# A mixture-of-experts kernel: up weights rounded one block further ahead, three WKV units moved into the stage before, one scaling pass moved from VectorE to ScalarE

## The chip, the cores and the metric

One core of one Trainium2 chip. The metric is the device time of one execution in microseconds; less is better. Engines are PE (TensorE), DVE (VectorE), ACT (ScalarE), POOL (GpSimd) and SP (SyncE, which issues most DMAs).

## What is computed

`x` is (4, 512, 512). Two layers follow each other:

```python
x = x + ffn0(wkv0(x, k, k))      # k = fside_BxSxS_0
x = x + ffn1(wkv1(x, k, k))

def wkv(r, k, v, w, u, time_emb):     # for each channel, along the 512 tokens
    ek, ekv = exp(min(k, 30)), exp(min(k, 30)) * v
    nf, df = forward scans of ekv, ek:   a = a * decay + ekv
    nb, db = backward scans of the same
    euk = exp(min(u + k, 30))
    num, den = nf + nb - ekv + euk * v, df + db - ek + euk
    return sigmoid(r) * num / max(den, 1e-8) * (0.8 + 0.2 * tf)
```

`ffn0` has a gate that picks 2 of 16 experts for each token (512 -> 352 -> 512, SwiGLU) and a shared expert of width 704. `ffn1` is 512 -> 2048 -> 512 with ternary weights (`weight_quant`: the weight times the inverse of its mean magnitude, rounded, clipped to -1..1) and 8-bit activations. Only the ratio num / den of `wkv1`, with its factor, is needed before `x` of the second layer is known.

## The kernel before

Products of layer 0 are made from float32 values split in two: a rounded high part and the rest, the low part; three products (high x high, high x low, low x high) are summed. Splitting is ACT's (the rounding copy) and then POOL's or DVE's (the subtraction).

A **WKV unit** is one batch element and 128 channels; there are 16 for each layer. A unit is two clips (DVE), two exps (ACT), a product with k for each exp, four scans of 512 elements, two sums, a clamp, a reciprocal and a product that gives the ratio (DVE).

Each engine has its program written out by hand; the order of work is the order in the text, and engines wait for each other by semaphores. Barriers stand between three stages.

*First stage.* WKV of layer 0 (`mix_scans`, `mix_rest`), gate, and shared expert, four batch elements in turn. The shared expert's hidden layer has six slices of up to 128 channels; `up_half` and `down` on PE, `tanh(b, f)` and `h_hi(b, f)` (the high part) on ACT, `hidden(b, f)` on DVE, `h_lo(b, f)` (the low part) on POOL. In the tail, with the last batch element, DVE chooses experts and places rows (`choose`, `place_rows`, which ends with `winv`), and POOL issues 32 indirect DMAs (`scatter`), some before each `h_lo`, that lay the token rows in memory in order of experts.

*Second stage.* 47 blocks of 128 rows, each block with one expert. For block i PE turns the rows (`turn_x`), multiplies with the up weights (`up`, 24 products), turns the hidden layer of block i - 1 and multiplies block i - 2 with its down weights (`down`). ACT does `a_hi`, the tanh of the gate (`gatev`), `b_hi`, `evict`; DVE `a_lo`, `hidden`, `b_lo`. Weights of an expert are loaded raw into `rawu` and `rawd` (one buffer each), rounded by ACT (`split_up` four operations, `split_down` three) and subtracted by POOL into one of two sets. `more[i]` says that block i is the first of its expert and another expert follows: the next expert's up weights are rounded in body i on ACT, and its down weights in body i + 1.

Every three blocks are a period (`part` 0, 1, 2). In a period DVE also does one WKV unit of layer 1 (`early`, `late`, `finish`), and a piece (128 x 1024) of the ternary weights goes through two passes on DVE (the first in part 1 scales and clips from below, the second in part 2 clips from above and rounds) and one on ACT (`ternary`). Before the tanh in part 2, ACT waits for DVE's second pass (`rounded`).

*Third stage.* Rows are gathered and weighted, and layer 1's feed-forward runs over 16 tiles.

## Time and profile before

| | us |
|---|---|
| median of 3 runs | 1106.67 |
| lowest, highest | 1104.4, 1107.37 |
| the profiled execution's own time | 1107.81 |
| its span (first to last instruction) | 1106.1 |

The profile is of one execution. PE is busy 800.3 us of the span, DVE 918.0, ACT 524.1, POOL 454.2. A busy PE is not PE at its peak, since the ends of matmuls are modelled. Durations of neighbouring instructions on one engine overlap by up to 0.1 us; from start to start is the better measure of a series.

### The profile page before, as it was taken

How to read it: one execution, taken by the hardware profiler on the slowest of the kernel's cores; microseconds unless marked ns; L12 is line 12 of the kernel's file. 1: busy time of each engine (PE TensorE's matmuls, PEld its weight loads, DVE VectorE, ACT ScalarE, POOL GpSimd, SP SyncE). 2: the span in 40 equal slices, each digit the busy share in tenths (PEclk: the TensorE clock that was granted, in tenths of full speed). 3: DMA queues.
4: the chain of work that ended last, by engine and by line, in shares of the span. 5: the costliest groups of instructions: out<-in, count | busy, mean ns of one | idle time of the engine just before them, and what ended most of it. 6: DMA issues, size and time to landing. Idle time of an engine off the chain costs nothing. (4 is left out here: it accounts for less than half of the span.)

```text
span 1106.1 us, 15681 instructions
## 1 busy us (share of the span) xinstructions
PE 800.3 (72%) x3948; PEld 608.8 (55%) x3949; DVE 918.0 (83%) x979; ACT 524.1 (47%) x858; POOL 454.2 (41%) x352
## 2 busy tenths in 40 slices
PE   1036878898998469968877877989814777768764
PEld 1025656676775369867766866878712333333332
DVE  7998989999720399988979978999926999999885
ACT  3335632323121443444434443563314888888884
POOL 4763234414357560455065164461054544452210
PEclk9998889898998789979978988999966789998898
DMA  3327742310135844455554554662175334431111
GB/s 120 107 74 276 257 144 94 134 67 20 39 129 204 277 139 151 158 194 168 164 172 134 177 164 144 216 207 100 40 231 149 86 98 95 113 87 39 38 39 39
DMA packets 66243, 146.02 MB, mean 132 GB/s; under 512 B 7731, under 2 KB 7731, under 8 KB 65907
## 3 DMA queue, kind: packets, MB, share of 16 engines
q1 hardware_dynamic: 54422, 112.68, 31.1%
q0 software_dynamic: 9728, 25.17, 9.0%
q10 hardware_dynamic: 2016, 7.34, 2.1%
q8 instruction: 24, 0.39, 0.1%
q14 instruction: 53, 0.43, 0.1%
HBM read 103.75 MB, written 41.42 MB: 131 GB/s over the span
## 5 line engine op out<-in xcount | busy, mean ns | idle before, releaser
L1003 POOL TENSOR_TENSOR wul<-rawu,wuh 128x704 f32 (+1 forms) x64 | 113.9, 1811 | 169.9 <-ACT wuh L1044 169.9
L1237 PE MATMUL ps<-wuh,ah 128*128 x376 | 136.5, 363 | 42.2 <-POOL wul L1003 38.5
L1237 PE MATMUL ps<-wul,ah 128*128 x376 | 129.7, 345 | 0.0
L1237 PE MATMUL ps<-wuh,al 128*128 x376 | 129.4, 344 | 0.0
L777 PE MATMUL ps_u<-xh,s13h 128*128 128x512 f32 (+1 forms) x192 | 83.8, 437 | 38.9 <-DVE hf L613 20.3
L1237 PEld LDWEIGHTS ps<-wuh,ah 128*128 128x128 f32 x376 | 78.1, 208 | 50.5 <-issue 50.4
L1567 PE MATMUL ps_i<-wq,xqT 128*128 128x512 bf16 x256 | 75.6, 462 | 33.5 <-DVE pre L1514 32.4
L1069 ACT ACTIVATE gatev<-ps 128x352 f32<-128x352 f32 x47 | 21.8, 463 | 158.8 <-DVE piece L1164 80.7
L1007 POOL TENSOR_TENSOR wdl<-rawd,wdh 128x512 f32 (+3 forms) x48 | 66.1, 1405 | 44.7 <-ACT wdh L1050 44.7
L777 PE MATMUL ps_u<-xl,s13h 128*128 128x512 f32 (+1 forms) x192 | 80.7, 420 | 0.0
L777 PE MATMUL ps_u<-xh,s13l 128*128 128x512 f32 (+1 forms) x192 | 80.1, 417 | 0.0
L1237 PEld LDWEIGHTS ps<-wul,ah 128*128 128x128 f32 x376 | 78.8, 210 | 0.0
L1237 PEld LDWEIGHTS ps<-wuh,al 128*128 128x128 f32 x376 | 78.3, 208 | 0.0
L1610 PE MATMUL ps_z<-wq,hqT 128*128 128x512 bf16 x256 | 64.3, 409 | 12.6 <-ACT hqT L1404 12.6
L1567 PEld LDWEIGHTS ps_i<-wq,xqT 128*128 128x128 bf16 x256 | 28.0, 114 | 76.2 <-issue 58.7
L777 PEld LDWEIGHTS ps_u<-xh,s13h 128*128 128x128 f32 (+1 forms) x192 | 37.9, 198 | 54.1 <-DVE hf L613 35.4
L1250 PE MATMUL ps_o<-wdh,bh 128*128 x141 | 62.1, 440 | 5.1 <-DVE bl L1113 4.7
L406 POOL TENSOR_TENSOR hl<-hf,hh 128x512 fp32r<-128x512 f32 (+1 forms) x24 | 33.8, 1415 | 72.9 <-ACT hh L504 72.8
L1378 POOL TENSOR_TENSOR rstd<-msv,half 128x1 f32<-128x1 f32 x16 | 13.9, 869 | 109.6 <-ACT msv L1429 109.6
L1250 PE MATMUL ps_o<-wdl,bh 128*128 x141 | 57.8, 410 | 0.0
L1250 PE MATMUL ps_o<-wdh,bl 128*128 x141 | 57.5, 408 | 0.0
L757 PE MATMUL ps_t<-ident,mixed 128*128 128x128 f32 x64 | 11.9, 318 | 62.1 <-DVE mixed L217 62.1
(229 smaller groups left out, 2358.9 us busy)
## 6 DMA issues: line engine op xcount, KB each, us to landing
rawu<-w SPq DMA_DIRECT2D x64, 352.0 KB, 3.5
rows_in<-xslots SPq DMA_DIRECT2D x47, 256.0 KB, 3.0
yslots<-y_sb SPq DMA_DIRECT2D x47, 256.0 KB, 2.8
xslots<-zero SPq DMA_DIRECT2D x9, 1280.0 KB, 6.3
k_in<-kT SPq DMA_DIRECT2D x32, 256.0 KB, 3.2
rawd<-w SPq DMA_DIRECT2D x32, 256.0 KB, 3.7
piece<-wp SPq DMA_DIRECT2D x16, 512.0 KB, 4.5
raw<-wp ACTq DMA_DIRECT2D x14, 512.0 KB, 4.2
```

Source lines behind the costliest of these rows:

```text
L406: pool.tensor_tensor(hl[0:r, f], hf[0:r, f % 2], f32(hh[0:r, f]), ALU.subtract).then_inc(s["h_lo"], 1)
L757: last = pe.transpose(ps_t[:, t], m[:, t * P:(t + 1) * P], ident[:])
L777: last = pe.matmul(ps_u[0:r, f % 2, w], l_, r_[:, b % 2, c], start=(c == 0 and i == 0), stop=(c == CK - 1 and i == 2))
L1003: pool.tensor_tensor(buffer(wul, n, j), rawu[:, j], f32(buffer(wuh, n, j)), ALU.subtract).then_inc(s["pool_lo"], 1)
L1007: pool.tensor_tensor(buffer(wdl, n, j)[0:r], rawd[0:r, j], f32(buffer(wdh, n, j)[0:r]), ALU.subtract).then_inc(s["pool_lo"], 1)
L1069: act.activation(gatev[:], ps_1[:, p, 0:F], ACT.Tanh, scale=0.5).then_inc(s["tanh"], 1)
L1237: last = pe.matmul(ps[:, p, 0:F], l_[:, p, c], r_, start=(c == 0 and k == 0), stop=(c == CK - 1 and k == 2))
L1250: last = pe.matmul(ps_o[:], l_[0:r, p, f], r_, start=(f == 0 and k == 0), stop=(f == FT - 1 and k == 2))
L1378: pool.tensor_tensor(col(rstd, t), col(msv, t), half[:, 0:1], ALU.pow).then_inc(s["rstd"], 1)
L1567: pe.matmul(ps_i[:, n * C:(n + 1) * C], xqT[:, t % 2, c], w1q[:, 2 * c + n // 2, (n % 2) * C:(n % 2 + 1) * C], start=c == 0, stop=False)
L1610: last = pe.matmul(ps_z[:], hqT[:, k], w2q[:, k // 2, (k % 2) * C:(k % 2 + 1) * C], start=k == 0, stop=k == IK - 1)
```

## The change

- *One more block ahead.* An expert's up weights are rounded one block earlier: in body i ACT looks at `more[i + 1]`, right after `b_hi` and ahead of `evict`; in body 0 it does the rounds of blocks 0 and 1. SP loads for `more[i + 2]`, POOL subtracts in the same order. Down weights stay where they were; POOL's one counter becomes two.
- *Joined units.* Units 0 to 2 of the second WKV move to the first stage's tail, with their loads on SP, exps on ACT and all else on DVE, between the slices of the hidden layer. The second stage does the 13 that are left in periods 0 to 12; periods 13 to 15 have none.
- *Scaling.* ACT scales a piece and adds the rounding constant in one pass at the end of part 0; DVE clips both sides in one pass in part 1. ACT's wait for DVE moves from before the tanh to `ternary`.

```diff
+        EARLY = 3
...
+        def early_units(s, bufs, ps_d):
+            k_in, ev, uv, fw, bw = bufs[0], bufs[2][:, 0], bufs[3][:, 0], bufs[4], bufs[5]
+
+            def load_k1(sp, u):
+                if u >= 2:
+                    sp.wait_ge(s["l1_uv"], u - 1)
+                sp.dma_start(k_in[:, u % 2], kT[u // CK, u % CK]).then_inc(s[f"l1_k{u % 2}"], 16)
+
+            def exps1(act, u):
+                act.wait_ge(s["l1_clipped"], 2 * u + 1)
+                act.activation(ev[:, 1], ev[:, 1], ACT.Exp).then_inc(s["l1_exped"], 1)
+                act.wait_ge(s["l1_clipped"], 2 * u + 2)
+                act.activation(uv[:, 1], uv[:, 1], ACT.Exp).then_inc(s["l1_exped"], 1)
+
+            def clip1(dve, u):
+                dve.wait_ge(s[f"l1_k{u % 2}"], 16 * (u // 2 + 1))
+                wait(dve, s["l1_step"], 8 * (u - 1) + 6)
+                dve.tensor_scalar(ev[:, 1], k_in[:, u % 2], 30.0, None, ALU.min).then_inc(s["l1_clipped"], 1)
...
+            def scans1(dve, u):
...
+            def sums1(dve, u):
...
+            def ratio1(dve, u):
...
@@ first stage, sync @@
-                for b in range(B - 2, B):
-                    for t in range(TT):
-                        y_out(b, t)
+                y_out(B - 2, 0)
+                y_out(B - 2, 1)
+                sp.wait_ge(s["held"], 2)
+                load_k1(sp, 0)
+                load_k1(sp, 1)
...
+                load_k1(sp, 2)
+                for t in range(TT):
+                    y_out(B - 1, t)
@@ first stage, scalar @@
                 for t in range(TT):
                     evict(b - 1, t)
+                    if t == 2:
+                        exps1(act, 0)
                 h_hi(b, 0)
                 for f in range(1, SFT):
                     tanh(b, f)
                     h_hi(b, f)
+                    if f % 2 == 0:
+                        exps1(act, f // 2)
@@ first stage, vector @@
+                    dve.wait_ge(s["x_lo"], NUNIT)
+                    dve.tensor_copy(ps_d[:], decay1).then_inc(s["held"], 1)
+                    dve.wait_ge(s["held"], 2)
...
-                for f in range(1, SFT):
-                    hidden(b, f)
+                clip1(dve, 0)
+                scans1(dve, 0)
+                hidden(b, 1)
+                sums1(dve, 0)
+                hidden(b, 2)
+                ratio1(dve, 0)
+                clip1(dve, 1)
+                hidden(b, 3)
+                scans1(dve, 1)
+                hidden(b, 4)
+                sums1(dve, 1)
+                ratio1(dve, 1)
+                clip1(dve, 2)
+                hidden(b, 5)
+                scans1(dve, 2)
+                sums1(dve, 2)
+                ratio1(dve, 2)
@@ second stage @@
+            NV = NUNIT - EARLY
+            LOOPS = PER * NV // (2 * PER)
+
+            def has_unit(v):
+                return type(v) is not int or v < NV
@@ second stage, sync @@
                     if here:
                         when_more(sp, i, turn, down_weights)
                     if ahead:
-                        when_more(sp, i + 1, turn, up_weights)
+                        when_more(sp, i + 2, turn, up_weights)
@@ second stage, gpsimd @@
-                split(0, 0)
-                with pool.Fori(0, NBLK - 1) as i:
-                    when_more(pool, i, turn_after, split)
+                split_up(0, 0)
+                split_down(0, 0)
+                when_more(pool, 0, turn_after, split_up)
+                when_more(pool, 1, turn_after, split_up)
+                with pool.Fori(0, NBLK - 3) as i:
+                    when_more(pool, i + 2, turn_after, split_up)
+                    when_more(pool, i, turn_after, split_down)
+                for i in range(NBLK - 3, NBLK - 1):
+                    when_more(pool, i, turn_after, split_down)
@@ second stage, scalar @@
-                    if part == PER - 1:
-                        act.wait_ge(s["rounded"], u + 1)
                     act.wait_ge(s["up_done"], i + 2)
...
                         b_hi(i - 1, 1 - p)
+                    for k in ((at, at + 1) if is_first(i) else (at + 1,)) if ahead else ():
+                        follows, n = held[k]
+                        with act.If(follows > 0):
+                            split_up(n)
                     if type(i) is not int or i >= 2:
                         evict(i - 2, p)
...
-                    if not is_last(i):
-                        follows, n = held[at]
-                        with act.If(follows > 0):
-                            split_up(n)
+                    if part == 0:
+                        scaled(u, p)
                     if part == PER - 1:
                         ternary(u, part_parity(p, part))
-                        exps(u + 1)
+                        if has_unit(u + 1):
+                            exps(u + 1)
+
+                def scaled(m, p):
+                    act.wait_ge(s[f"w_in{p}"], 8 * (m - p) + 16)
+                    act.activation(piece[p][:], piece[p][:], ACT.Copy, bias=ROUND, scale=winv1[:, ds(m)]).then_inc(s["scaled"], 1)
 
                 def ternary(m, p):
+                    act.wait_ge(s["rounded"], m + 1)
@@ second stage, vector @@
-                        dve.wait_ge(s[f"w_in{p}"], 8 * (u - p) + 16)
-                        dve.tensor_scalar(piece[p][:], piece[p][:], winv1[:, ds(u)], -1.0, ALU.mult, ALU.max).then_inc(s["scaled"], 1)
-                    if part == 2:
                         dve.wait_ge(s["scaled"], u + 1)
-                        dve.tensor_scalar(piece[p][:], piece[p][:], 1.0, ROUND, ALU.min, ALU.add).then_inc(s["rounded"], 1)
-                        if type(u) is not int or u < NUNIT - 1:
-                            clip(u + 1, 1 - p)
+                        dve.tensor_scalar(piece[p][:], piece[p][:], ROUND - 1.0, ROUND + 1.0, ALU.max, ALU.min).then_inc(s["rounded"], 1)
+                    if part == 2 and has_unit(u + 1):
+                        clip(u + 1, 1 - p)
...
                 def late(u, p, part):
 
+                    if not has_unit(u):
+                        return
```

How it moves instructions. First, ACT in the first stage's tail, from the high part of slice 2 to that of slice 5 (`th` is the tanh, `hh` the high part). Before:

```order
L504 ACTIVATE hh<-hf 128x512
L497 ACTIVATE th<-ps_u 128x512
L504 ACTIVATE hh<-hf 128x512
L497 ACTIVATE th<-ps_u 128x512
L504 ACTIVATE hh<-hf 128x512
L497 ACTIVATE th<-ps_u 64x512
L504 ACTIVATE hh<-hf 64x512
```

With the change:

```order
L572 ACTIVATE hh<-hf 128x512
L316 ACTIVATE ev<-ev 128x512
L318 ACTIVATE uv<-uv 128x512
L565 ACTIVATE th<-ps_u 128x512
L572 ACTIVATE hh<-hf 128x512
L565 ACTIVATE th<-ps_u 128x512
L572 ACTIVATE hh<-hf 128x512
L316 ACTIVATE ev<-ev 128x512
L318 ACTIVATE uv<-uv 128x512
L565 ACTIVATE th<-ps_u 64x512
L572 ACTIVATE hh<-hf 64x512
```

The two exps of unit 1 now stand ahead of the tanh of slice 3, those of unit 2 ahead of the tanh of slice 5 (64 partitions).

Second, DVE in the same tail, behind the slice-1 pair, with the change (before, the pairs L681 and L685 followed each other with nothing between):

```order
L339 TENSOR_TENSOR uv<-uv,k_in 128x512
L341 SCALAR_TENSOR_TENSOR fw<-bw,decay,fw 128x2x511
L345 TENSOR_TENSOR fw<-fw,uv 128x1024
L681 SCALAR_TENSOR_TENSOR th<-th,ps_u 128x512
L685 SCALAR_TENSOR_TENSOR hf<-th,ps_u 128x512
L349 TENSOR_SCALAR fw<-fw 128x512
L351 RECIPROCAL fw<-fw 128x512
L353 SCALAR_TENSOR_TENSOR ratio<-fw,unit_out 128x512
L323 TENSOR_SCALAR ev<-k_in 128x512
L324 TENSOR_SCALAR uv<-k_in,unit_u 128x512
L681 SCALAR_TENSOR_TENSOR th<-th,ps_u 128x512
L685 SCALAR_TENSOR_TENSOR hf<-th,ps_u 128x512
```

The sums of unit 0 stand ahead of slice 2 and its ratio and the clips of unit 1 ahead of slice 3.

Third, ACT in the second stage, block 2. Before, up weights came after `evict` and the down weights:

```order
L1025 ACTIVATE ah<-ps_x 128x512
L1069 ACTIVATE gatev<-ps 128x352
L1031 ACTIVATE bh<-ps_h 128x384
L1039 ACTIVATE y_sb<-ps_o 128x512
L1076 COMPARE_AND_BRANCH
```

With the change (the branch leads to four rounding copies, of which the first is shown):

```order
L1127 ACTIVATE ah<-ps_x 128x512
L1171 ACTIVATE gatev<-ps 128x352
L1133 ACTIVATE bh<-ps_h 128x384
L1176 COMPARE_AND_BRANCH
L1145 ISA
L1146 ISA
L1146 ACTIVATE wuh<-rawu 128x704
```

The rounding of up weights (`wuh`) stands right behind `bh` and ahead of `evict`.

## Rows read from the trace of the kernel before

**Rows 1.** Chain of waits, its first piece: start us, length us, what

```profile
810.72 0.85 issue
```

**Rows 2.** Busy time of each engine in two stretches: from:to, length, engines

```profile
306.80:362.60 55.80, 50.11 (x194) 35.81 (x192) 6.88 (x11) 10.03 (x17) 33.29 (x33) 0.94 0.40 153
362.60:810.70 448.10, 356.75 (x1880) 319.43 (x1880) 397.51 (x431) 193.22 (x348) 179.43 (x112) 0.89 0.51 162
```

**Rows 3.** Timeline of ACT, second stage: start us, us, operation [idle before it]

```profile
406.11 0.46 ACT L1069 ACTIVATE gatev<-ps 128x352 f32<-128x352 f32 x1 [9.19 <-DVE piece L1164]
...
737.61 0.46 ACT L1069 ACTIVATE gatev<-ps 128x352 f32<-128x352 f32 x1 [7.30 <-DVE piece L1164]
...
767.90 0.47 ACT L1069 ACTIVATE gatev<-ps 128x352 f32<-128x352 f32 x1 [0.37 <-PE ps L1237]
...
774.60 0.47 ACT L1069 ACTIVATE gatev<-ps 128x352 f32<-128x352 f32 x1 [2.22 <-PE ps L1237]
...
794.34 0.47 ACT L1069 ACTIVATE gatev<-ps 128x352 f32<-128x352 f32 x1 [3.25 <-PE ps L1237]
```

**Rows 4.** Waits of DVE from 406 to 738: total us, times, longest

```profile
DVE al L1109 <- ACT ah L1025: 19.7, 9, 4.6
DVE gatev L1118 <- ACT gatev L1069: 5.7, 5, 1.6
```

**Rows 5.** Timeline of DVE, period without weight rounds

```profile
408.17 3.34 DVE L1187 RECIPROCAL fw<-fw 128x512 f32<-128x512 f32 x1
...
412.08 0.74 DVE L1143 SCALAR_TENSOR_TENSOR ratio<-fw,unit_out 128x512 f32<-128x512 f32 x1
...
415.00 2.33 DVE L1139 TENSOR_TENSOR_SCAN fw<-ps_d,ev 128x512 f32<-128x512 f32 x2
...
420.05 1.27 DVE L1157 SCALAR_TENSOR_TENSOR fw<-bw,decay,fw 128x1022 f32<-128x1022 f32 x1
...
421.24 0.75 DVE L1161 TENSOR_SCALAR piece<-piece,winv 128x1024 f32<-128x1024 f32 x1
...
423.36 0.68 DVE L1179 TENSOR_TENSOR uv<-uv,k_in 128x512 f32<-128x512 f32 x1
...
424.08 1.23 DVE L1182 TENSOR_TENSOR fw<-fw,uv 128x1024 f32<-128x1024 f32 x1
...
425.33 0.43 DVE L1184 TENSOR_SCALAR fw<-fw 128x512 f32<-128x512 f32 x1
...
427.21 0.48 DVE L1134 TENSOR_SCALAR uv<-k_in,unit_u 128x512 f32<-128x512 f32 x1
...
429.06 3.34 DVE L1187 RECIPROCAL fw<-fw 128x512 f32<-128x512 f32 x1
```

**Rows 6.** Timelines of DVE, ACT, POOL and PE, first stage's tail

```profile
306.64 0.17 DVE L700 COPY winv<-wmean 128x16 f32<-128x16 f32 x1
...
317.02 0.59 ACT L497 ACTIVATE th<-ps_u 128x512 f32<-128x512 f32 x1
...
335.92 0.59 ACT L497 ACTIVATE th<-ps_u 64x512 f32<-64x512 f32 x1 [2.82 <-PE ps_u L777]
...
342.18 1.27 POOL L406 TENSOR_TENSOR hl<-hf,hh 64x512 fp32r<-64x512 f32 x1
...
343.51 0.79 PE L795 MATMUL ps_y<-s2h,hh 64*128 64x512 f32 x1 [2.75 <-POOL hl L406]
...
356.29 0.96 POOL L426 DMA_INDIRECT xslots<-tok,slot  x1 [0.30 <-issue]
...
360.74 0.39 PE L795 MATMUL ps_u<-s2h,hl 64*128 64x512 f32 x1
```

**Rows 7.** The page's DMA issues: KB each, median us to landing

```profile
k_in<-kT SPq DMA_DIRECT2D x32, 256.0 KB, 3.2
```

**Rows 8.** Timelines of DVE and POOL around 397 to 405 us

```profile
396.98 7.89 DVE L1184 TENSOR_SCALAR fw<-fw 128x512 f32<-128x512 f32 x1
...
398.06 6.53 POOL L1003 TENSOR_TENSOR wul<-rawu,wuh 128x704 f32 x4
```

More of the change, by code:

```diff
@@ L884, in build @@
             block = st.enter_context(nc.Block())
-            decay1 = decay[:, 1].rearrange("p b c -> p (b c)")
-            out1 = unit_out[:].rearrange("p b c -> p (b c)")
-            u1 = unit_u[:].rearrange("p b c -> p (b c)")
             winv1 = winv[:].rearrange("p l n -> p (l n)")
@@ L901, in every_block @@
                     body(i, i % 2, i // PER, i % PER, held, i)
-                with eng.Fori(1, NBLK // R) as j:
+                with eng.Fori(1, LOOPS) as j:
                     held = {}
@@ L906, in every_block @@
                 held = {}
-                for i in range(R * (NBLK // R), NBLK):
+                for i in range(R * LOOPS, NBLK):
                     body(i, i % 2, i // PER, i % PER, held, i)
@@ L968, in body @@
                 def body(i, p, u, part, held, at):
-                    ahead = not (type(i) is int and i >= NBLK - 2)
+                    ahead = not (type(i) is int and i >= NBLK - 3)
                     here = not (type(i) is int and i >= NBLK - 1)
@@ L975, in body @@
                         store(i - 3, 1 - p)
+                    if part == 0 and (type(u) is not int or u >= 1) and has_unit(u + 1):
+                        k_load(u + 1, (p + 1) % 2, False)
                     if part == 0 and (type(u) is not int or 1 <= u < NUNIT - 1):
-                        k_load(u + 1, (p + 1) % 2, False)
                         piece_load(u + 1, (p + 1) % 2, False)
@@ L999, in _, with split_up, split_down @@
             def _(pool):
-                def split(i, n):
+                def split_up(i, n):
                     for j in range(NU):
                         pool.wait_ge(s["wu_hi"], NU * n + j + 1)
-                        pool.tensor_tensor(buffer(wul, n, j), rawu[:, j], f32(buffer(wuh, n, j)), ALU.subtract).then_inc(s["pool_lo"], 1)
+                        pool.tensor_tensor(buffer(wul, n, j), rawu[:, j], f32(buffer(wuh, n, j)), ALU.subtract).then_inc(s["wu_lo"], 1)
+                def split_down(i, n):
                     for j in range(ND):
@@ L1006, in split @@
                         pool.wait_ge(s["wd_hi"], ND * n + j + 1)
[L1007 to L1011 removed]
+                        pool.tensor_tensor(buffer(wdl, n, j)[0:r], rawd[0:r, j], f32(buffer(wdh, n, j)[0:r]), ALU.subtract).then_inc(s["wd_lo"], 1)
+                split_up(0, 0)
[7 more added lines that the diff above has]
+                    when_more(pool, i, turn_after, split_down)
             @block.scalar
@@ L1057, in body @@
                 def body(i, p, u, part, held, at):
-                    if not is_last(i):
-                        held[at] = looked_up(i)
-                    if not is_first(i) and at - 1 not in held:
-                        held[at - 1] = looked_up(i - 1)
+                    ahead = not (type(i) is int and i >= NBLK - 2)
+                    if ahead:
+                        held[at + 1] = looked_up(i + 1)
+                    for k in (at - 1, at):
+                        if k not in held and not (is_first(i) and k < at):
+                            held[k] = looked_up(i + k - at)
                     if not is_last(i):
                         a_hi(i + 1, 1 - p, not is_first(i))
-                    if part == PER - 1:
-                        act.wait_ge(s["rounded"], u + 1)
                     act.wait_ge(s["up_done"], i + 2)
@@ L1100, in _ @@
                 evict(NBLK - 2, (NBLK - 2) % 2)
-                act.wait_ge(s["rounded"], NW)
                 ternary(NW - 1, (NW - 1) % 2)
@@ L1142, in finish @@
                     dve.wait_ge(s["step"], STEPS * u + 8)
-                    dve.scalar_tensor_tensor(out=ratio[:, ds(u)].rearrange("p a t -> p (a t)"), in0=fw[:, 0],
-                                             scalar=out1[:, ds(u)], in1=fw[:, 1],
+                    dve.scalar_tensor_tensor(out=ratio[:, ds(u + EARLY)].rearrange("p a t -> p (a t)"), in0=fw[:, 0],
+                                             scalar=out1[:, ds(u + EARLY)], in1=fw[:, 1],
                                              op0=ALU.mult, op1=ALU.mult).then_inc(s["ratio"], 1)
@@ L1207, in _ @@
                 b_lo(NBLK - 1, (NBLK - 1) % 2)
-                early(NUNIT - 1, (NUNIT - 1) % 2, PER - 1)
-                late(NUNIT - 1, (NUNIT - 1) % 2, PER - 1)
-                finish(NUNIT - 1)
             @block.tensor
```

57 lines of the change are left out of this document (45 added, 12 removed).

## The prediction

> **What bounds the kernel now.** I read the chain of waits first, then busy time by stretch, then timelines of ACT, DVE, POOL and PE. The chain reaches back only to 810.72, the start of the third stage [rows 1]: barriers cut the stages apart. The change touches the tail of the first stage (306.8 to 362.6) and the second stage (362.6 to 810.7). In the first stretch DVE is busy 6.9 of 55.8 us and PE 50.1; in the second DVE works 398 of 448 us and PE 357 [rows 2]. So the tail is PE's (with POOL's scatters between), and the second stage is mostly DVE's.
>
> In the second stage the tanh of each block is a good clock. Period 0's third block has it at 406.11 and period 12's at 737.61, so 12 periods of three blocks take 331.5 us [rows 3]. DVE waits 19.7 + 5.7 = 25.4 us in that time [rows 4]. A period with nothing in its way takes 429.06 - 408.17 = 20.9 us from one reciprocal to the next [rows 5]; 12 of them are 250.8. What is left, 331.5 - 25.4 - 250.8 = 55.3 us, is DVE instructions that last longer than in that period. Rows 8 show how: a clamp whose price is 0.43 [rows 5] took 7.89 us, and ended when POOL's four subtractions of up weights (1.6 us each) ended. I call this lock-out. It comes only where POOL rounds weights. PE alone needs 774.60 - 767.90 = 6.7 us a block [rows 3], 20.1 a period.
>
> **The change, part by part.**
>
> *Three WKV units in the first stage's tail.* Prices from rows 5, taken as there; I walk along DVE. It is free at 306.8 [rows 6] and copies the decay: 307.0. Only then may the first k be loaded, 3.2 us [rows 7]: 310.2. Two clips (0.48 each) 311.2, ACT's exp (as its tanh, 0.6) 311.8, one product 0.7 and four scans 4.6: 317.1. The second slice of the hidden layer (h1) has its tanh from 317.02 to 317.6 [rows 6] and is not late. Each h costs two operations of the size of the product, 1.4: 319.0. Sums 0.68 + 1.27 + 1.23 = 3.2: 322.2; h2: 323.6; ratio 0.43 + 3.34 + 0.74 = 4.5: 328.1; clips: 329.1. ACT has its two exps of unit 1 ahead of the fourth tanh, so h3 is behind exps and tanh, about 1.5: 330.6, done 332.0. Scans 5.3 and h4 1.4: 338.7. Sums, ratio, clips 8.7: 347.4. Then ACT's two exps and the last tanh, 1.5: 348.9; h5 done 350.3. Before, the last tanh was at 335.92 [rows 6], over 12 us earlier. POOL's low part of h5, at 342.18 before because POOL had scatters to issue [rows 6], now starts at 350.9 (after ACT's copy, 0.6), **8.7 us later**. PE's last chunk of the first down product waits for it (343.51 now), three more down products follow up to 361.1 [rows 6], and they move along: +8.7. DVE's last unit (scans, sums, ratio 13.0) ends at 363.3, under PE's 369.8. POOL's 11 scatters after h5 (1.27 apart) end at 357.2 now [rows 6], 366 then: covered by PE too, with 2.7 us of margin for landing. Bounds: +6.5 if starts overlap as neighbouring starts do in rows 5 (0.08 each), +13 if port conflicts with POOL's work come on top. I take +8.7, the walk itself.
>
> *The same three units gone from the second stage.* They leave the last three periods (blocks 39 to 46), where the scans, sums and reciprocal are gone and PE's 6.7 a block is the floor. The last weights are rounded about block 39, so there is little lock-out to save. From 737.61 to 794.34 it takes 56.7 us for 8 blocks [rows 3]; 8 x 6.7 = 53.6: **-3.1**. Some 42 us of DVE work leave, and nearly all was beside PE's work. After block 46 PE's last products set the end, as now: 0. Bounds 0 and -5.
>
> *ACT scales the pieces.* One pass of 0.75 (0.7 from start to start) leaves DVE in each period [rows 5]: 12 x 0.7 = **-8.4** where DVE bounds. ACT takes about 1.1 a period, in waits for PE: ACT is busy 193 of 448 us [rows 2]. 0 with that cover; 1.1 x 12 = +13 without.
>
> *Up weights one block ahead.* PE's wait for up weights in an expert's first block, where the expert before had a single block, goes. In such blocks DVE sleeps too: its 25.4 us of waits [rows 4] are what can go. The earlier round adds its own wait: ACT stands in the round until the raw weights have landed, and the raw buffer is free only when POOL is through with the expert before. I leave 8 of the 25.4: **-17.4**; bounds 0 and -25.4. POOL's total is unchanged, but DVE is awake for more of it: lock-out 55.3 becomes 60, **+4.7**; bounds 28 (half) and 88 (every burst of four and three, 10 us an expert, met early by 12 experts, with 3 us of unlocked DVE work over each). At the start two rounds now follow each other in block 0 and hold the next activations for some 9 us; DVE's clamp waited 7.9 there before [rows 8]. I count **-1.0**, bounds +5 and -5.
>
> The Trainium skill ("SBUF — State Buffer", "Who interferes with whom") says that whichever of DVE and GpSimd starts first gets the shared port pair for the whole instruction, and the other waits for it. By that rule a hold ends after 1.6 us at most, a burst behind a burst holds no more than a single one, and the +4.7 would be 0: 1087 in place of 1091. Here the clamp outlasted four POOL instructions [rows 8], so I keep the burst as the unit.
>
> **Sum**: 8.7 - 3.1 - 8.4 - 17.4 + 4.7 - 1.0 = -16.5. The profiled execution took 1107.8 us (1.1 above the median of the runs), which gives 1091.3. Forecast **1091**, its own range 1082 to 1101.
>
> **Rivals.**
>
> *Less lock-out.* Rounding up weights one block earlier moves the burst to another part of DVE's period; over the 3.3 us reciprocal it costs nothing. Lock-out 45 and waits 3: 20 less, **1071**. For it: many different phases already occur and 55 is their mean. Against: a shift by one block shifts all alike.
>
> *Joined bursts (slower).* Where several experts of one block follow each other (POOL's timeline has three groups of three rounds of up weights, 15 to 16 us apart), POOL now has the next up weights as soon as it has finished the last, and DVE's first SBUF operation waits through both; the activations' low part is behind it, so PE stops too. Each such place holds 6.5 us more, a burst [rows 8]; with five of them +33: **1124**. It decides from 16.5 / 6.5, two or three full holds more than I count. For it: the clamp met the end of one burst and sat out the next one [rows 8]. Against: a stopped PE also stops the tanh that starts the next round, which opens a gap.
>
> *The round is not a block ahead.* If the one raw buffer lets the next load start so late that ACT and PE wait as before, the 17.4 stay: **1108**, no change. Against: with an expert of two blocks or more the buffer is long free.
>
> *The scatters end the tail.* DVE's new products and sums in the tail may hold POOL's scatters; after h5 some 5 us of them lie beside 11 scatters, whose end at 366 and landing then pass PE's end by 4: **1095**. The rows of before have no DVE work beside the late scatters. The Trainium skill (the same page, "SBUF: two separate sides") has descriptor writing by GpSimd starve while a two-port DVE operation runs; by it this is what would come.
>
> **Chances.** Forecast 0.55, less lock-out 0.20, joined bursts 0.12, round not ahead 0.08, scatters 0.05. A measurement here can tell about 0.3% (3.3 us) from no change. Faster: 0.55 + 0.20 + 0.05 = 0.80; same 0.07 and slower 0.13, since part of the fourth case lies above 1110. The range 1070 to 1112 leaves out the joined bursts' 0.12 and some of the edges, 0.2 in all; its low end is the first rival with its own spread, its high end the case of no change with a tail of +13.
>
> **What would show it.** In the changed profile: the last tanh of the first stage at about 348 and the second stage starting near 371; the time between the tanhs of blocks 2 and 38 at 310 (331.5 now), DVE's waits in it at about 8; 6.7 a block from 38 on; the third stage as long as now. Wrong would be: the tail longer by under 6 or over 13; lock-out (the balance above, with 20.2 a period) outside 45 to 75; DVE's waits still above 20.

## The result and the profile after

The change takes **1079.49 us** in the median of 4 runs (1077.74 to 1081.79), the kernel before 1106.88 (1104.4 to 1107.37) beside it: ratio 0.9758, 95% interval 0.9733 to 0.9783. It is 27.4 us faster, where 16.5 were forecast. The profiled execution took 1077.74 us with a span of 1075.9. Against 1106.1 that is 30.2 less, and the stages divide it so:

| stretch | before | after | difference | forecast |
|---|---|---|---|---|
| start to second stage | 362.6 | 372.2 | +9.6 | +8.7 |
| to the tanh of block 2 | 43.5 | 41.1 | -2.4 | -1.0 |
| tanh of block 2 to that of 38 | 331.5 | 296.2 | -35.3 | -21.1 |
| tanh of block 38 to that of 46 | 56.7 | 58.6 | +1.9 | -3.1 |
| to the third stage | 16.4 | 12.9 | -3.5 | 0 |
| third stage | 295.4 | 294.9 | -0.5 | 0 |

The tail first: timelines of ACT, DVE, POOL and PE of the changed kernel, one row each of what [rows 6] showed.

```profile
348.52 0.57 ACT L565 ACTIVATE th<-ps_u 64x512 f32<-64x512 f32 x1
...
349.84 0.68 DVE L685 SCALAR_TENSOR_TENSOR hf<-th,ps_u 64x512 f32<-64x512 f32 x1
...
351.26 1.25 POOL L474 TENSOR_TENSOR hl<-hf,hh 64x512 fp32r<-64x512 f32 x1 [6.68 <-ACT hh L572]
...
352.57 0.79 PE L885 MATMUL ps_y<-s2h,hh 64*128 64x512 f32 x1 [10.18 <-POOL hl L474]
...
362.71 0.75 DVE L353 SCALAR_TENSOR_TENSOR ratio<-fw,unit_out 128x512 f32<-128x512 f32 x1
...
366.29 0.96 POOL L494 DMA_INDIRECT xslots<-tok,slot  x1 [0.30 <-issue]
...
372.22 0.09 DVE L1309 MEMSET hid<- 128x32 f32 x1 [8.76 <-PEq L362]
```

The walk along DVE (tanh 348.9, low part of slice 5 at 350.9, second stage at 371) holds within 1.3 us. PE's down products, which wait 10.18 us for that low part, end the stage; DVE's last ratio and POOL's last scatter lie before it.

In the second stage the two clocks of the forecast were the tanhs and DVE's waits. Timeline of ACT, then DVE's waits from 413 to 710 us (total us, times, longest), of the changed kernel:

```profile
413.28 0.47 ACT L1171 ACTIVATE gatev<-ps 128x352 f32<-128x352 f32 x1 [4.88 <-PE ps L1343]
...
709.51 0.46 ACT L1171 ACTIVATE gatev<-ps 128x352 f32<-128x352 f32 x1 [1.85 <-PE ps L1343]
...
768.10 0.47 ACT L1171 ACTIVATE gatev<-ps 128x352 f32<-128x352 f32 x1 [2.21 <-PE ps L1343]
```

```profile
DVE al L1218 <- ACT ah L1127: 25.5, 12, 5.9
```

DVE waits 25.5 us, as long as before (25.4, [rows 4]), where 8 were forecast. The balance of the forecast, 296.2 - 25.5 - 12 x 20.2, leaves 28.3 us of lock-out where 60 were forecast (55.3 before). So the saving is larger than forecast, DVE's waits gave none of it, and lock-out, forecast to grow, fell by 27. (A *hold* below is one DVE instruction's part of the lock-out: what it lasts over its price in an undisturbed period.) The split between the third and fourth row of the table depends on block 38, whose tanh waited for a DVE pass before and does not now; with block 40 as the border they are -28.9 (343.9 to 315.1) and -4.5 (44.3 to 39.8).

The view that shows where the time was is PE's waits in the whole second stage, which the prediction did not read. Of before:

```profile
PE ps L1237 <- POOL wul L1003: 38.5, 15, 6.8
PE ps_x L1219 <- DVE al L1109: 22.2, 10, 7.3
PE ps_h L1227 <- DVE bl L1113: 16.1, 4, 7.2
```

and of the changed kernel:

```profile
PE ps_x L1325 <- DVE al L1218: 33.3, 19, 5.7
PE ps_o L1356 <- ACT y_sb L1141: 8.1, 5, 4.2
...
PE ps L1343 <- POOL wul L1097: 4.8, 5, 2.1
...
PE ps_h L1333 <- DVE bl L1222: 1.2, 2, 0.9
```

PE's waits for the low part of the up weights (`wul`) fall from 38.5 to 4.8 us, those of `ps_h` for `bl` from 16.1 to 1.2; those for `al` grow by 11.1 and those for ACT's eviction are new. With the small ones, PE's waits in the stage come to 89.6 us before and 61.2 with the change, 28.4 less. The other 9.4 us of PE's balance is shorter busy time for the same 1880 products, 356.8 us in [rows 2] and 347.3 here, at a mean granted clock of 0.89 and 0.94 (busy time of the engines, granted clock behind the busy times, of the changed kernel):

```profile
372.22:781.00 408.78, 347.33 (x1880) 308.91 (x1880) 316.41 (x376) 209.27 (x358) 185.33 (x112) 0.94 0.55 175
```

The look-ahead alone has 353.8 us at 0.93. The prediction had no term for this, and no run separates it from the shorter waits; ends of matmuls are modelled, so its size is rough.

### The profile page after: what moved, and what is told of

The parts are those of the page before. It is cut to its first block and busy times, and to the rows that moved or that the text cites. A ratio compares the mean times of both kernels' runs of the same rounds, so it can differ in the third digit from the quotient of the medians.

```text
span 1075.9 us, 15872 instructions
## 1 busy us (share of the span) xinstructions
PE 786.0 (73%) x3948; PEld 596.4 (55%) x3949; DVE 880.5 (82%) x964; ACT 542.9 (50%) x874; POOL 465.5 (43%) x352
## 5 line engine op out<-in xcount | busy, mean ns | idle before, releaser
L1097 POOL TENSOR_TENSOR wul<-rawu,wuh 128x704 f32 (+1 forms) x64 | 117.2, 1861 | 125.0 <-ACT wuh L1146 124.9
L1343 PE MATMUL ps<-wuh,ah 128*128 x376 | 132.5, 352 | 11.1 <-issue 6.3
L1343 PE MATMUL ps<-wuh,al 128*128 x376 | 127.0, 338 | 0.0
L1343 PE MATMUL ps<-wul,ah 128*128 x376 | 126.9, 338 | 0.0
L867 PE MATMUL ps_u<-xh,s13h 128*128 128x512 f32 (+1 forms) x192 | 84.0, 438 | 37.5 <-DVE hf L685 20.7
L1673 PE MATMUL ps_i<-wq,xqT 128*128 128x512 bf16 x256 | 71.2, 442 | 33.9 <-DVE pre L1620 32.7
L1103 POOL TENSOR_TENSOR wdl<-rawd,wdh 128x512 f32 (+3 forms) x48 | 68.3, 1449 | 51.7 <-ACT wdh L1152 51.5
L1343 PEld LDWEIGHTS ps<-wuh,ah 128*128 128x128 f32 x376 | 76.0, 202 | 18.2 <-issue 18.2
L1218 DVE TENSOR_TENSOR al<-ps_x,ah 128x512 fp32r<-128x512 f32 x47 | 32.0, 680 | 56.1 <-ACT ah L1127 56.0
L1343 PEld LDWEIGHTS ps<-wul,ah 128*128 128x128 f32 x376 | 76.2, 203 | 0.0
L1343 PEld LDWEIGHTS ps<-wuh,al 128*128 128x128 f32 x376 | 75.8, 202 | 0.0
L474 POOL TENSOR_TENSOR hl<-hf,hh 128x512 fp32r<-128x512 f32 (+1 forms) x24 | 33.5, 1403 | 78.1 <-ACT hh L572 77.8
L1146 ACT ACTIVATE wuh<-rawu 128x704 f32 (+1 forms) x64 | 48.5, 792 | 37.1 <-DMA rawu<-w 36.7
L1325 PE MATMUL ps_x<-ident,rows_in 128*128 128x128 f32 x188 | 31.4, 292 | 39.1 <-DVE al L1218 33.3
L847 PE MATMUL ps_t<-ident,mixed 128*128 128x128 f32 x64 | 12.4, 326 | 64.7 <-DVE mixed L217 64.7
```

The source lines that it names most:

```text
L474: pool.tensor_tensor(hl[0:r, f], hf[0:r, f % 2], f32(hh[0:r, f]), ALU.subtract).then_inc(s["h_lo"], 1)
L867: last = pe.matmul(ps_u[0:r, f % 2, w], l_, r_[:, b % 2, c], start=(c == 0 and i == 0), stop=(c == CK - 1 and i == 2))
L1097: pool.tensor_tensor(buffer(wul, n, j), rawu[:, j], f32(buffer(wuh, n, j)), ALU.subtract).then_inc(s["wu_lo"], 1)
L1103: pool.tensor_tensor(buffer(wdl, n, j)[0:r], rawd[0:r, j], f32(buffer(wdh, n, j)[0:r]), ALU.subtract).then_inc(s["wd_lo"], 1)
L1146: act.activation(buffer(wuh, n, j), rawu[:, j], ACT.Copy).then_inc(s["wu_hi"], 1)
L1343: last = pe.matmul(ps[:, p, 0:F], l_[:, p, c], r_, start=(c == 0 and k == 0), stop=(c == CK - 1 and k == 2))
```

## The experiments

Each kernel is cut from the change or from before; twelve were run. "Tail" is from DVE's `winv` to the start of the second stage: what lies ahead of `winv` is the same code in all of them, yet `winv` came between 304.7 and 310.5 us from profile to profile, so stages are compared and not the time from the start. Stage lengths are of one profile each; three kernels with the same second stage (the change and the two new tails) have 408.8 to 409.7 us, and five with the same tail 65.0 to 65.2, so differences of about 1 us say nothing. One table serves all (us; the last column is PE's wait for `wul` in the second stage).

| kernel | ratio to before, interval | tail | second stage | wait |
|---|---|---|---|---|
| before | 1 | 56.0 | 448.1 | 38.5 |
| units alone | 1.0007, 0.9990 to 1.0025 | 65.2 | 436.2 | 37.4 |
| scaling alone | 0.9995, 0.9975 to 1.0014 | 55.8 | 442.6 | 35.8 |
| up round first | 1.0050, 1.0024 to 1.0076 | 55.8 | 452.2 | 28.7 |
| look-ahead alone | 0.9748, 0.9713 to 0.9783 | 55.9 | 421.8 | 4.4 |
| look-ahead, scaling | 0.9729, 0.9706 to 0.9752 | 55.9 | 416.1 | 5.0 |
| look-ahead, units | 0.9795, 0.9771 to 0.9819 | 65.0 | 412.6 | 4.4 |
| the change (all three) | 0.9758, 0.9733 to 0.9783 | 65.0 | 408.8 | 4.8 |
| down round first | 0.9776, 0.9755 to 0.9796 | 65.1 | 411.5 | 4.4 |
| first new tail | 0.9719, 0.9697 to 0.9741 | 60.1 | 409.7 | 4.8 |
| second new tail | 0.9695, 0.9664 to 0.9726 | 57.8 | 409.5 | 6.1 |
| eviction first | 0.9743, 0.9717 to 0.9768 | 57.8 | 414.8 | 5.1 |

### The three parts by themselves

The look-ahead alone is the change with its units back in the second stage (`EARLY = 0`) and DVE's two passes over a piece as before.

```diff
-        EARLY = 3
+        EARLY = 0
...
+                    if part == PER - 1:
+                        act.wait_ge(s["rounded"], u + 1)
...
-                    if part == 0:
-                        scaled(u, p)
...
```

> Before plus the look-ahead alone (up weights one block earlier, ahead of evict and of the down round); no early units, DVE scales the pieces. Theory H (in the trace of before, DVE's holds of 3.4 to 8 us all fall in a round of up weights that runs directly behind a round of down weights, and this order no longer occurs): lock-out between the tanhs of blocks 2 and 38 falls from 55 to about 30, time 1107 - 25 to 30 = 1077 to 1082. Theory P (the look-ahead removes PE's waits, as the prediction put it, and lock-out stays at 55 to 60): 1107 - 13 = 1094, lock-out 55 or more.

Units alone and scaling alone take the look-ahead out instead; this is its part of the diff on SP and ACT.

```diff
-                        when_more(sp, i + 2, turn, up_weights)
+                        when_more(sp, i + 1, turn, up_weights)
...
-                    for k in ((at, at + 1) if is_first(i) else (at + 1,)) if ahead else ():
-                        follows, n = held[k]
-                        with act.If(follows > 0):
-                            split_up(n)
                     if type(i) is not int or i >= 2:
                         evict(i - 2, p)
...
+                    if not is_last(i):
+                        follows, n = held[at]
+                        with act.If(follows > 0):
+                            split_up(n)
```

> Before plus the three early units alone. Both theories: the first stage ends 9 us later (measured in the change), the last three periods give back 3 to 6: 1107 + 4 = 1111. If DVE's work of 42 us less mattered in the second stage beyond periods 13 to 15, it would be 1100 or less.

> Before plus ACT's scaling alone (with the wait for DVE moved behind the tanh). Theory P: 0.7 us in each of 12 periods that DVE bounds, 1107 - 8 = 1099. Theory H: 1097 to 1101 too, plus a gain where the second pass of a piece had been held in part 2 (5.8 and 5.7 us in the trace of before) if no other operation is held in its place: 1090. If ACT became late: 1107 or more.

Measured: 1077.91, 1105.57 and 1104.83 us (before: 1106.43). The look-ahead alone is as fast as all three parts together; the other two alone can't be told from nothing. The look-ahead came out as theory H had it, and the next experiments ask whether the holds are its cause; units (1111 expected) and scaling (1099 or 1090 expected, or 1107 and more) missed all that was said ahead. For the units the second stage gives back 11.9 us and the tail takes 9.2. For the scaling the second stage is 5.5 shorter in the profiles, and the medians show 1.6, with an interval that includes no change: less than the 8.4 that 12 passes of 0.7 come to. DVE's holds between the tanhs of blocks 2 and 38 sum to 66.3 us there against 55.6, but most of that is the border: block 2's tanh no longer waits for DVE, and the clamp of [rows 8] (396.98, ahead of the tanh at 406.11 [rows 3]) now falls behind it. Timelines of ACT and DVE of the scaling alone:

```profile
396.43 0.45 ACT L1141 ACTIVATE gatev<-ps 128x352 f32<-128x352 f32 x1
```

```profile
396.60 7.92 DVE L1263 TENSOR_SCALAR fw<-fw 128x512 f32<-128x512 f32 x1
```

Without this clamp the holds sum to 58.8, 3.2 more than before. That may eat a part of what the pass gives; where the rest went is not shown.

The two remaining pairs were run later, to see whether scaling or units are worth more once the look-ahead is in.

> The change with its units taken out: up weights one block ahead and ACT scaling; all 16 units in the second stage. Theory A (look-ahead breaks the chain through the up round, after which DVE bounds, so that the scaling, worth nothing alone, is worth its price; the units are worth nothing here): tanh of block 2 to tanh of block 38 296 us as in the change (304.3 with the look-ahead alone), second stage starting near 361, total 1077.9 - 8 = 1070. Rival B (scaling is worth nothing on top either; the 8 us between the look-ahead alone and the change come from phases shifted by the tail): 304 between the tanhs, total 1078.

> The change with DVE scaling as before: look-ahead and units. Theory A: 304 between the tanhs of blocks 2 and 38, second stage starting near 372, total 1079.5 + 8 = 1087, and slower than the look-ahead alone (1077.9) since the units' tail of +9.6 is given back only in part. Rival B: 296 between the tanhs, total as the change, 1079.5.

Measured: 1077.24 and 1082.81 us (before: 1107.16). Neither theory holds whole: for look-ahead with scaling the window came out as theory A had it and the total as rival B; for look-ahead with units the window (305.8 us) is nearer to A's and the total, 1082.8, lies between the two. Between the tanhs of blocks 2 and 38 the look-ahead alone takes 304.3 us and look-ahead with scaling 296.6, which is the 8 of theory A; but between those of blocks 2 and **40** it is 319.2 and 316.5. Blocks 2 and 38 are both third blocks of a period, whose tanh waits for DVE's second pass where DVE scales; block 38 of before shows it, 7.30 us for `piece` [rows 3]. Removing that wait makes this one tanh early and the next block long. So the window of the prediction flatters the scaling. By whole stages it is worth 5.5, 5.7 and 3.8 us (on before, on the look-ahead, on look-ahead with units), and the units 11.9, 9.2 and 7.3 for a tail of 9.1. In the order look-ahead, scaling, units the profiles add up to the whole: -26.3 - 5.7 - 7.3 + 9.1 = -30.2. The second pair has 0.9795 against 0.9748 without the units; the intervals overlap, so a small loss is not shown, and the stages (9.2 against 9.1) say nothing either.

### Is it the holds of DVE? The up round ahead of the down round, without looking ahead

Long holds, 3 to 8 us over the price, came in before only where an up round stands right behind a down round. This kernel is before with the two exchanged in the body, and with two counters on POOL.

```diff
+                    if not is_last(i):
+                        follows, n = held[at]
+                        with act.If(follows > 0):
+                            split_up(n)
                     if not is_first(i):
                         follows, n = held[at - 1]
                         with act.If(follows > 0):
                             split_down(n)
-                    if not is_last(i):
-                        follows, n = held[at]
-                        with act.If(follows > 0):
-                            split_up(n)
```

> Before with one thing changed: ACT and POOL do the up round of a block ahead of its down round, with no look-ahead and nothing else moved. Theory H: no up round directly behind a down round, so the six holds over 3 us (34 us together) shrink to one POOL instruction each (about 1.5): 1107 - 25 = 1082, lock-out near 30. Theory P: PE gets up weights 1.7 us earlier in a handful of blocks, lock-out stays near 55: 1107 - 8 = 1099.

Measured: 1111.10 us, 0.5% slower; both theories had it faster. The long holds are gone (none over 1.6 us; 37.9 us of holds between the tanhs instead of 55.6), and DVE's waits rise from 25.4 to 51.8. PE still waits 28.7 us for `wul`, and its waits for `al` double. First lines of its waits in the second stage:

```profile
PE ps_x L1225 <- DVE al L1115: 46.1, 15, 9.1
PE ps L1243 <- POOL wul L1003: 28.7, 17, 3.4
```

So this order takes the long holds away and gains nothing. It does not show yet that they cost nothing, because it brings a wait of its own: ACT now stands in the up round until the raw weights have landed, ahead of the next activations. ACT's waits for raw up weights in the second stage, of before and of this kernel:

```profile
ACT wuh L1044 <- DMA rawu<-w: 4.1, 4, 1.3
```

```profile
ACT wuh L1050 <- DMA rawu<-w: 26.0, 14, 6.2
```

The opposite test puts the down round back in front in the change, with eviction and down round ahead of the up round on ACT, and down ahead of up on POOL.

```diff
-                    for k in ((at, at + 1) if is_first(i) else (at + 1,)) if ahead else ():
...
                     if type(i) is not int or i >= 2:
                         evict(i - 2, p)
...
                             split_down(n)
+                    for k in ((at, at + 1) if is_first(i) else (at + 1,)) if ahead else ():
...
```

> The change with the down round and evict ahead of the up round on ACT and POOL, look-ahead kept. What decides the long holds is whether an up round can follow a down round directly: it can again, so holds of 3 to 8 us should be back in the trace, lock-out from 28 to 45 or more. Theory B (DVE's balance sets the time): 1079.5 + 15 = 1095. Theory C (the chain PE, tanh, ACT's round, POOL's round sets it, and a hold only takes the place of a wait): waits fall as holds rise, and the time is within 5 of 1080.

Measured: 1081.57 us (before: 1105.72), the second stage 2.7 us longer than in the change. Theory C has it. Two long holds are back (10.0 and 7.5 us over the price), and DVE's waits fall from 25.5 to 14.4. So with 17 us of long holds back the stage is only 2.7 us longer. Even that can't be put down to them, since this kernel also moves the eviction, which by itself cost 5.3 us (the last experiment). The longest hold, in the timelines of DVE and POOL of this kernel:

```profile
630.66 10.39 DVE L1293 TENSOR_SCALAR fw<-fw 128x512 f32<-128x512 f32 x1
```

```profile
626.56 5.21 POOL L1103 TENSOR_TENSOR wdl<-rawd,wdh 128x512 f32 x3 [2.10 <-ACT wdh L1152]
631.73 6.59 POOL L1097 TENSOR_TENSOR wul<-rawu,wuh 128x704 f32 x4
638.29 3.89 POOL L1103 TENSOR_TENSOR wdl<-rawd,wdh 128x512 f32 x3
```

The clamp that costs 0.43 begins in a down round, lasts through all four subtractions of the up round behind it, as in [rows 8], and here through two of the three of the next down round as well: it ends at 641.05, the second of them at about 640.89. In the change, two up rounds right behind each other (eight subtractions without a gap) let the same clamp in after 1.8 us; timelines of POOL and DVE of the change:

```profile
470.62 16.66 POOL L1097 TENSOR_TENSOR wul<-rawu,wuh 128x704 f32 x8 [7.52 <-ACT wuh L1146]
```

```profile
480.30 1.78 DVE L1293 TENSOR_SCALAR fw<-fw 128x512 f32<-128x512 f32 x1
```

### A path that doesn't pass through DVE's units

If the time comes from the way through the rounds, it must be there with DVE nearly idle. Both kernels leave the WKV of the second stage out (but for the clips and exps of one unit); the rest is before and the change.

```diff
             def has_unit(v):
-                return type(v) is not int or v < NV
+                return False
```

> Before without the second WKV in the second stage: all its scans, sums, reciprocals and products are left out (the clips and exps of one unit stay), so the ratio that the third stage reads is not computed. DVE's work falls from 20.9 to about 7 us a period. Theory B (DVE bounds the second stage of before): the time between the tanhs of blocks 2 and 38 falls from 331.5 to 270 or less. Theory C (the chain of the up rounds bounds the blocks of short experts): those blocks stay at 14 to 15 us each, and it falls only to 290 to 310.

> The change without the second WKV in the second stage (three units stay in the tail; the rest of the ratio is not computed). Theory B: between the tanhs of blocks 2 and 38 PE's floor of 36 x 6.7 = 241 shows, 245 at most. Theory C: with the look-ahead POOL's rounds and the raw loads still cost 2 to 5 us in each block of a short expert, 255 to 270 against 296.2 with the WKV; the rest of the distance to 241 is DVE's.

Measured, one run each: 1061.92 and 1056.10 us. The second stage takes 404.5 and 386.3 us, and the time between the tanhs of blocks 2 and 38 is 299.3 and 279.7 us. The first lies in theory C's 290 to 310. The second lies outside both theories (245 at most, and 255 to 270): more is left of the delay than expected. DVE sleeps 173 and 188 us in that time, and still before needs 12 to 16 us for most blocks whose expert has one block; times from tanh to tanh:

| blocks | 12, 13, 14 | 20, 21 | 28, 29, 30 |
|---|---|---|---|
| before | 10.9, 15.5, 15.3 | 14.5, 15.6 | 12.9, 15.7, 9.6 |
| before, no WKV | 11.9, 16.4, 14.7 | 13.5, 15.7 | 12.4, 15.5, 8.6 |
| the change | 13.8, 8.4, 10.1 | 9.4, 14.5 | 9.8, 12.6, 12.2 |
| the change, no WKV | 11.6, 9.8, 8.3 | 8.1, 14.8 | 9.8, 11.6, 11.8 |

The first line of PE's waits in the second stage of before without the WKV is the same as with it:

```profile
PE ps L1318 <- POOL wul L1070: 34.3, 12, 6.5
```

and of the change without the WKV the same wait is:

```profile
PE ps L1343 <- POOL wul L1097: 3.9, 3, 2.6
```

So the way from PE's up products over the tanh, ACT's round and POOL's round to the next block's up products binds these blocks, whatever DVE does, and the look-ahead cuts it: 18.2 us of the stage with hardly any load on DVE, 26.3 with it (look-ahead alone). The 18.2 hold the scaling too, which with DVE idle half of the time can bring little. The other 8 us of the 26.3 appear only with DVE loaded, and no run takes them apart.

The change has a wait of its own as well, for the raw up weights; ACT's waits in its second stage:

```profile
ACT wuh L1146 <- DMA rawu<-w: 36.7, 28, 4.4
```

They were 4.1 before, are 35.7 with the look-ahead alone and 37.5 in the change without the WKV. Part of what still lies between 279.7 us and PE's 241 (36 x 6.7) may be here; no run takes this wait away.

### The tail

In the change, slice 5 is late because two units stand ahead of it on DVE. Two new orders do all slices before the third unit. The first one has, behind slice 2: clips of unit 1, ratio of unit 0, slice 3, scans of unit 1, slice 4, its sums, slice 5. The second one takes slices 3, 4 and 5 forward by one more step each; it is shown (DVE's order against the change's; ACT's exps follow).

```diff
                 hidden(b, 2)
-                ratio1(dve, 0)
+                hidden(b, 3)
                 clip1(dve, 1)
-                hidden(b, 3)
-                scans1(dve, 1)
+                ratio1(dve, 0)
                 hidden(b, 4)
-                sums1(dve, 1)
-                ratio1(dve, 1)
-                clip1(dve, 2)
+                scans1(dve, 1)
                 hidden(b, 5)
+                sums1(dve, 1)
+                clip1(dve, 2)
+                ratio1(dve, 1)
```

> The change with its tail in another order: unit 1's clips ahead of unit 0's ratio, slice 5 right after unit 1's sums, unit 2's clips and exps behind slice 5. By the walk along DVE with the same prices, slice 5 is through DVE at 342.6, its low part starts at 343.5 instead of 351.3, and the first stage ends 8 us sooner (364, as against 372). Theory W (the tail's 9 us are the late slice and nothing else): 1079.5 - 8 = 1071. Rival: the second stage waits for something else at its start (raw weights, piece loads) and takes part back: 1075.

> The change with DVE's tail in yet another order: slices 3 and 4 of the hidden layer ahead of the work that made them late in the last order tried, so slice 5 is done some 4 us earlier. Theory A (the tail's end is PE's four down products, which wait for the low part of slice 5): from winv to the start of the second stage 57 us (60.1 with the last order, 65.0 in the change, 56.0 before), DVE's last ratio then ends it together with PE; total 1075.2 - 3 = 1072. Rival B (POOL's order of scatters or DVE's own work, 53 us of it behind winv, ends it): 60 again, total 1075.

Measured: 1075.24 (before: 1105.72) and **1071.57 us** (before: 1107.16), tails of 60.1 and 57.8 us after 65.0 in the change and 56.0 before. The first order won 4.9 us of the tail where 8 were expected. Its total is the rival's 1075, but not by the rival's way, since the second stage took nothing back (409.7 after 408.8). The scans of unit 1 still held slice 4, and POOL's low part of slice 5 began at 348.33, 39.3 behind `winv` (44.1 in the change, 35.5 before). Of the second order the interval of the ratio, 0.9664 to 0.9726, lies under that of the change: it has the lowest median of all. It came out as theory A had it (57 and 1072). Its low part of slice 5 begins 36.8 behind `winv`, and DVE's last ratio now lies just under the end of the stage. Timelines of POOL and DVE of the second:

```profile
344.88 1.49 POOL L474 TENSOR_TENSOR hl<-hf,hh 64x512 fp32r<-64x512 f32 x1
```

```profile
363.76 0.75 DVE L353 SCALAR_TENSOR_TENSOR ratio<-fw,unit_out 128x512 f32<-128x512 f32 x1
365.91 0.09 DVE L1311 MEMSET hid<- 128x32 f32 x1 [1.40 <-PEq L362]
```

The last experiment takes the second order and empties a block's output ahead of the up round.

```diff
+                    if type(i) is not int or i >= 2:
+                        evict(i - 2, p)
                     for k in ((at, at + 1) if is_first(i) else (at + 1,)) if ahead else ():
...
-                    if type(i) is not int or i >= 2:
-                        evict(i - 2, p)
```

> The last tail order, and ACT empties a block's output (evict) ahead of the up round instead of behind it. Theory A (with the look-ahead the round stands in front of the eviction, and PE waits 11.5 us in the second stage for the emptied buffer): these waits go to 0 to 1 us, the second stage takes 409.5 - 7 = 402 us, total 1071.6 - 7 = 1065. Rival B (the eviction waits for PE's product, 22.5 us in all in the change, and now holds the round and the next activations back by as much; PE's waits for DVE's low part grow by what the others lose): second stage 409 or longer, total 1071 to 1076.

Measured: 1078.58 us (before: 1106.87), 5.3 us more in the second stage: theory B, by more than it had allowed. PE's waits in the second stage with the eviction behind the round,

```profile
PE ps_x L1327 <- DVE al L1220: 31.0, 20, 5.9
PE ps_o L1358 <- ACT y_sb L1143: 11.5, 5, 4.1
```

and ahead of it:

```profile
PE ps_x L1327 <- DVE al L1220: 43.0, 22, 5.6
...
PE ps_o L1358 <- ACT y_sb L1143: 0.9, 1, 0.9
```

The 10.6 us of waits for the eviction went, and 12.0 for `al` came: ACT waits for PE's product before it may evict (51.5 us of such waits in the stage, 39.9 with the eviction behind the round), and the round and the next activations stand behind that.

## Why the prediction was right and where it was not

Direction and range held (1079.5 in 1070 to 1112). But the number was 11.5 us too high, outside the forecast's own range of 1082 to 1101 and nearer to the first rival (1071). Two of its own signs of being wrong came: lock-out of 28.3 (45 to 75 allowed) and DVE's waits of 25.5 (20 allowed). The look-ahead was priced 12.6 us too low, and that is nearly the whole miss. Scaling was priced 2.7 us too high and the units 4.2 too low (taken on top of the look-ahead, in this order); these two partly cancel, which is luck.

**The tail, +8.7: right** (+9.1 from `winv`). Each experiment that kept the order has 65.0 to 65.2. The last tanh was forecast at 348 and came at 348.52. The fourth rival (scatters) did not come about: three scatters lasted 1.74 to 1.83 us instead of 0.96 while DVE's sums ran, but the last one ended 5 us before the stage.

**The look-ahead, -17.4 + 4.7 - 1.0 = -13.7: the step that failed.** Alone it is worth 26.3 us of the second stage. "In such blocks DVE sleeps too: its 25.4 us of waits are what can go": they did not go: the six kernels with the look-ahead that kept the change's order on ACT have 25.4 to 26.0 us, and that with the eviction first 33.5. "I leave 8 of the 25.4" allowed for ACT's wait for raw weights; that wait came, 36.7 us after 4.1, larger than allowed for. The prediction took DVE as the engine whose balance is the stage (250.8 + 25.4 + 55.3) and priced PE's wait by DVE's sleep. What went was PE's wait for the low weights, 38.5 us to 4.8, readable in the view of PE's waits before. In DVE's balance the lock-out fell instead, from 55.6 to 29.6 us of holds, which the prediction had going up by 4.7. The long holds are no price by themselves: with the look-ahead and 17 us of them back the stage is 2.7 us longer. The runs without the WKV show the bound of the short experts' blocks: a chain over ACT and POOL, worth 18.2 of the 26.3 us with DVE mostly idle. That DVE's holds and waits are two faces of the same delay is the reading that fits these runs; for the other 8 us it is argued, not shown.

**Scaling, -8.4: too much.** By stages 3.8 to 5.7 us, on its own not measurable. The term was to hold "where DVE bounds", and it was counted in all 12 periods, while part of them is bound by the chain above. That ACT's 13 us would be covered is not contradicted: no second stage grew by the pass.

**Units in the second stage, -3.1: too little.** 7.3 to 11.9 us in the pairs. The blocks to the 46th behaved nearly as said, on look-ahead and scaling: from its start to the tanh of block 46 the stage takes 398.6 us without units moved and 395.9 with, -2.7. "After block 46 PE's last products set the end, as now: 0" is the step of this term that failed: that end is 17.4 us without the units moved and 12.9 with. Timeline of DVE of before, its end of the second stage:

```profile
804.45 0.56 DVE L1113 TENSOR_TENSOR bl<-ps_h,bh 128x384 fp32r<-128x384 f32 x1 [2.67 <-ACT bh L1031]
804.92 0.68 DVE L1164 TENSOR_SCALAR piece<-piece 128x1024 f32<-128x1024 f32 x1
805.52 3.35 DVE L1187 RECIPROCAL fw<-fw 128x512 f32<-128x512 f32 x1
808.90 0.75 DVE L1143 SCALAR_TENSOR_TENSOR ratio<-fw,unit_out 128x512 f32<-128x512 f32 x1
```

The last unit's reciprocal and ratio end at 809.65, 1.2 us before the third stage. And "6.7 a block from 38 on" holds from block 40 on, not before: block 39 takes 12.14 us in the change: block 38's tanh comes early, without the 7.30 of [rows 3], and block 39's own activations stand behind the last unit's reciprocal (716.37 to 719.71, the low part at 719.63, the tanh at 721.65). Without the WKV that block takes 6.1.

**Rivals.** "Less lock-out" (1071) named what happened to DVE's holds but gave a cause, the phase, that the runs don't support: the holds over 3 us come only where an up round stands directly behind a down round, and an order without them gained nothing. "Joined bursts" did not come, although rounds did join (the 16.66 us row): no hold there exceeded 1.5 us over the price. By the Trainium skill ("SBUF — State Buffer", "Who interferes with whom") the engine that issued first has the shared ports for its whole instruction and the other blocks. That would end a hold after one subtraction. With the up round first the trace agrees (holds of up to 1.6 us, one subtraction), and behind a down round it does not (10.39 us in the row above). The measurement decides. What lets DVE in between in one order and not in the other was not settled: POOL's subtractions follow each other without a gap in both.

## What to carry to other kernels

Price a wait on the engine that waits, and check the chain that it belongs to: an engine that works 89% of a stage can still be no bound in the blocks that matter, and its idle time is not the price of another engine's wait. Before you count a gain in full, ask what a version without that engine's load would take. When you change an order to remove one delay, look at the waits of every engine that stands in it: the exchange of the rounds took the holds away and brought 22 us of waits for raw weights. Compare stages from barrier to barrier, or at least between points with the same kind of wait: here the choice of block 38 showed 7.7 us, of which 2.7 were left at block 40. When work is moved into an idle tail, place it behind the last thing that the tail's bound waits for; the same three units cost 9 us in one order and 2 in another.

## What the runs showed of the hardware

- A DVE clamp of 0.43 us lasted 7.9 us in before and 10.4 us with the down round first, both times where POOL's subtractions of down weights were followed at once by those of up weights. It lasted 1.8 us beside eight subtractions of up weights in a row.
- In the tail POOL's indirect DMA issues took 0.96 us, but 1.74, 1.79 and 1.83 us in three places while DVE's sums ran (a scalar_tensor_tensor and a tensor_tensor with both inputs in SBUF). Overlap alone does not decide: in the second new tail, issues at 343.90 and 358.49 beside the same two operations took 0.96. Timelines of POOL and DVE of the change:

```profile
320.42 1.74 POOL L494 DMA_INDIRECT xslots<-tok,slot  x1 [0.30 <-issue]
```

```profile
320.06 1.28 DVE L341 SCALAR_TENSOR_TENSOR fw<-bw,decay,fw 128x1022 f32<-128x1022 f32 x1
321.44 1.23 DVE L345 TENSOR_TENSOR fw<-fw,uv 128x1024 f32<-128x1024 f32 x1
```

- The time ahead of `winv`, the same code in every kernel, came out between 304.7 and 310.5 us in 14 profiles.
